# GpSimd's low parts wait for ScalarE's high part alone: one change in the experts part of a fused attention and product-key layer

## The chip, the core and the metric

The program runs on one core of a Trainium2 chip. The metric is the time on the device in microseconds (us), the median of several runs. The engines are named as in the profile: PE is TensorE, DVE is VectorE, ACT is ScalarE, POOL is GpSimd, SP is SyncE.

## What is computed

A layer of gated linear attention is followed by a product-key mixture of experts, each with a layer norm ahead and a residual. x has 2 x 4096 tokens of 256 numbers. The change lies in the second half only:

```python
q = jnp.einsum('bnd,de->bne', x, w_q)          # then a batch norm over all tokens
sim = jnp.einsum('pbnhd,hkpd->pbnhk', q, keys)  # two sides, 8 heads, 64 keys
sx, ix = jax.lax.top_k(sim[0], TOPK)
sy, iy = jax.lax.top_k(sim[1], TOPK)
all_scores = sx[..., :, None] + sy[..., None, :]     # 8 x 8 for each head
all_indices = ix[..., :, None] * NUM_KEYS + iy[..., None, :]
scores, pk = jax.lax.top_k(all_scores, TOPK)
indices = jnp.take_along_axis(all_indices, pk, axis=-1)   # of 4096 experts
h = jnp.einsum('bnd,bnhkd->bnhk', x, down_embed[indices])
h = jax.nn.softmax(scores, axis=-1) * gelu_new(h)
out = jnp.einsum('bnhk,bnhkd->bnd', h, up_embed[indices])
```

## The kernel before

The first part of the program (to about 1300 us) is the attention and the folding of the batch norm into the keys. The second is `experts`. It gathers nothing: PE multiplies all tokens with all 4096 experts, and a matrix of routing weights, zero but for the chosen experts, gates the result.

**Tiles.** The 8192 tokens are cut into 64 subtiles (m) of 128. An expert's number is split in a high half (128 values, `EHI`) and a low half (32 values, `ELO`), and the work of a subtile into 8 steps j (`AG` = 8). For the gates, a subtile's tokens are cut into 8 groups of 16, for the matmuls with the down table the 32 low values into 8 groups of 4.

**What happens to a subtile**, spread over several periods:

- PE: `sims` (scores against the keys, `ps_s`), `turn` (a transpose of the routing values), `hidden` (L1698 to L1700, x times the down table into `ps_h`), `weights` (L1712, products of one-hot pieces `uh` and `vl` into `ps_a`, the routing weights), `combine` (L1723 to L1725, gated values `gp` times the up table into the single bank `ps_o`).
- ACT: copies of scores (L1576), `gelu` of `ps_h` into `stage` (L1592), `high`, the float16 high part of the gated values, `gp[i][:, 0]` (L1601), decoding of routing values, the softmax's exp (L1542, which needs a table load, as the gelu after it does), `turned` (L1586, copies of routing values for the one-hot comparisons).
- DVE: the top-8 searches `largest`, `indices`, `best`, `places` (MAX8 and FIND_INDEX8), the one-hot comparison `marks` (L1799, tile `oh`), `normal` (L1805 and on), `experts_of` (L1817), the one-hot pieces for PE, `high_hot` (L1836, tile `uh`) and `low_hot` (L1839, L1841, L1842, tile `vl`), the `gate` (L1849: `stage` times `ps_a`, eight in a subtile), and `finish` (L1856, tile `ey`: `ps_o` and the residual).
- POOL: `sums` and `decode` (five short additions each, the helper `pairs`, L65 to L69), `lookup` in two halves (L1485, tile `ohc`), `routed` (L1490, L1491), and `low` (L1502): what the float16 rounding of the gated values left over, `gp[i][:, 1]`, also float16, from `stage` and `gp[i][:, 0]`.

**The order** is written out by hand. Each engine has a function `period`, called once a subtile, and `passes` runs it 64 times: twice in the code, 29 x 2 in a loop, four times in the code. `left` is the number of subtiles that are left, so that the last periods leave out the work for later subtiles. The engines meet through semaphores that count up for the whole part. The order of DVE's `period` (from L1886 on) decides where the pieces of this text stand. By gates, it is: gate 0, `finish` (m - 2), `largest`, `high_hot(m, 2)`; gate 1, eight `indices`, `low_hot(m, 2)`; gate 2, `experts_of`, three `indices`, `high_hot(m, 3)`; gate 3, five `indices`, `low_hot(m, 3)`; gate 4, `best` (eight MAX8 and L1788, tile `ex`), `high_hot(m + 1, 0)`; gate 5, `places`, `low_hot(m + 1, 0)`; gate 6, `normal`, `marks`, `high_hot(m + 1, 1)`; gate 7, `low_hot(m + 1, 1)`.

**The part that the change touches.** A gate j is followed by ACT's high part j, and that by POOL's low part j. Before the low part, POOL waits for `s_gp`, which the high part counts up. In the kernel before it also waits for a one-hot piece of DVE: for even j for `s_uh`, which `high_hot` counts up, for odd j for `s_oc`, which `low_hot` counts up. The piece is in each case the one that stands ahead of gate j + 1 in DVE's order (ahead of gate 0 of the next subtile for j = 7). The value of the low part doesn't depend on it. Between the low parts stand, in POOL's order, `lookup(m + 2, 0)` ahead of low part 0, `lookup(m + 2, 1)` and low part 1 behind it, then `sums(m + 3)`, `routed(m + 2)` behind low part 4 and `decode(m + 3)` behind low part 5.

PE's `combine(m, 0)` waits for all eight low parts of m (`s_gl`) and for `finish(m - 1)` (`s_y`), which frees the bank `ps_o`; it stands in PE's period m + 1, behind `hidden(m + 2, 1)`. ACT's first gelu of m + 1 waits for the low parts of m - 1, because they read `stage`. DVE's `gate` waits for `weights` (`s_a`), PE's `weights` for `low_hot` (`s_oc`) and for gates of two steps back (`s_g`), `normal` for ACT's exp (`s_exp`).

Of the kernel before, what the change touches and what calls it, by code (L numbers as in the profile page):

```python
# [21 lines left out]
NQ = 4  # L22
# [40 lines left out]
def pairs(eng, dst, a, b):  # L63

    eng.tensor_tensor(dst[:, :, 0:8], inner(a[:, :, 0], 8), b[:, :, 0:8], ALU.add)  # L65
    eng.tensor_tensor(dst[:, :, 8:12], inner(a[:, :, 1], 4), b[:, :, 0:4], ALU.add)
    for r in (2, 3):
        eng.tensor_tensor(dst[:, :, 8 + 2 * r:10 + 2 * r], inner(a[:, :, r], 2), b[:, :, 0:2], ALU.add)
    eng.tensor_tensor(dst[:, :, 16:20], a[:, :, 4:8], inner(b[:, :, 0], 4), ALU.add)  # L69
# [1228 lines left out]
def experts(nc, x1_dram, x2t_dram, out, stage, res):  # L1298
# [10 lines left out]
    with ExitStack() as ctx:  # L1309
# [6 lines left out]
        def sem(name):  # L1316
            return ctx.enter_context(nc.semaphore(name))
# [69 lines left out]
        s_uh = sem("e_uh")  # L1387
        s_oc = sem("e_oc")
# [10 lines left out]
        def reach(eng, sem_, n):  # L1399

            if not (isinstance(n, int) and n <= 0):
                eng.wait_ge(sem_, n)
# [9 lines left out]
        def passes(eng, period):  # L1412

            def body(it, first, left):
                for i in range(2):
                    period(it * 2 + i, it, i, first and i == 0, left - i)

            body(0, True, SUBTILES)
            with nc.Fori(1, SUBTILES // 2 - 2, engines=bass.OrderedEngineSet([eng.engine]), hint_back_edge=True) as it:
                body(it, False, SUBTILES)  # L1420
            body(SUBTILES // 2 - 2, False, 4)
            body(SUBTILES // 2 - 1, False, 2)
# [3 lines left out]
        @block.sync  # L1426
        def _(sp):
            def load_xs(m, i):
                reach(sp, s_simh, 2 * m - 2)
                sp.dma_start(xs[i][:].rearrange("p a c t -> p (a c t)"),  # L1430
                             x2t_v[:, bass.ds(m, 1), :, :].rearrange("p m k t -> p (m k t)")).then_inc(s_xs[i], 16)

            def load_xt(m, i):
                reach(sp, s_h, (m - 1) * AG)
                sp.dma_start(xt[i][:].rearrange("p a c t -> p (a c t)"),
                             x2t_v[:, bass.ds(m, 1), :, :].rearrange("p m k t -> p (m k t)")).then_inc(s_xt[i], 16)

            def load_x1(m, i):
                reach(sp, s_y, m - 1)
                sp.dma_start(x1[i][:], x1_v[:, bass.ds(m, 1), :].rearrange("p m e -> p (m e)")).then_inc(s_x1[i], 16)  # L1440

            def store(m, i):
                sp.wait_ge(s_y, m + 1)
                sp.dma_start(out[bass.ts(m, P), :], y[i][:]).then_inc(s_st, 16)

            load_xs(0, 0)
            load_xs(1, 1)
            load_xt(0, 0)
            load_xt(1, 1)
            load_xs(2, 0)  # L1450
            load_xs(3, 1)

            def period(m, it, i, first, left):
                if left > 4:
                    load_xs(m + 4, i)
                if left > 2:
                    load_xt(m + 2, i)
                load_x1(m, i)
                if not early(m):
                    store(m - 2, i)  # L1460

            passes(sp, period)
            store(SUBTILES - 2, 0)
            store(SUBTILES - 1, 1)
            sp.wait_ge(s_st, 16 * SUBTILES)

        @block.gpsimd
        def _(pool):
            def decode(m):

                pool.wait_ge(s_ij, m + 1)
                pairs(nc.gpsimd, code, ix[:], iy[:])
                pool.drain().then_inc(s_dec, 1)

            def sums(m):
                pool.wait_ge(s_big, m + 1)
                pairs(nc.gpsimd, cand, s8[:, 0:FH, :], s8[:, FH:QG, :])
                pool.drain().then_inc(s_sum, 1)

            def lookup(m, half):  # L1480
                if half == 0:
                    pool.wait_ge(s_oh, m + 1)
                    reach(pool, s_ec, m)
                hs = slice(half * FH // 2, (half + 1) * FH // 2)
                nc.gpsimd.tensor_tensor(ohc[:, hs], oh[:, hs], code[:, hs].rearrange("p h (o c) -> p h o c", o=1).broadcast_to(  # L1485
                    [P, FH // 2, TOPK, CAND]), ALU.mult).then_inc(s_ohc, 1)

            def routed(m):
                pool.wait_ge(s_part, m + 1)
                nc.gpsimd.tensor_tensor(rt[:, 3], pf[:].rearrange("p h k -> p (h k)"), rt[:, 2], ALU.subtract)  # L1490
                nc.gpsimd.tensor_tensor(rt[:, 1], ecode[:], el[:], ALU.subtract).then_inc(s_rt, 1)  # L1491

            def low(m, i, j, left):

                pool.wait_ge(s_gp, m * AG + j + 1)
                if left > 1 or j < 4:
                    if j % 2:
                        pool.wait_ge(s_oc, NQ * m + j // 2 + 3)
                    else:
                        pool.wait_ge(s_uh, NQ * m + j // 2 + 3)  # L1500
                ts = slice(j * 16, (j + 1) * 16)
                nc.gpsimd.tensor_tensor(gp[i][:, 1, :, ts], gh[i][:, j], gp[i][:, 0, :, ts], ALU.subtract).then_inc(s_gl, 1)  # L1502

            for k, value in enumerate((-(ELO - 1) / (2.0 * ELO), ROUNDER, -ROUNDER, -ROUNDER * ELO)):
                nc.gpsimd.memset(shift[:, k:k + 1], value)
            pool.drain().then_inc(s_shift, 1)
            sums(0)
            decode(0)
            lookup(0, 0)
            lookup(0, 1)  # L1510
            sums(1)
            routed(0)
            decode(1)
            lookup(1, 0)
            lookup(1, 1)
            sums(2)
            routed(1)
            decode(2)

            def period(m, it, i, first, left):  # L1520
                if left > 2:
                    lookup(m + 2, 0)
                low(m, i, 0, left)
                if left > 2:
                    lookup(m + 2, 1)
                low(m, i, 1, left)
                if left > 3:
                    sums(m + 3)
                for j in range(2, AG):
                    low(m, i, j, left)  # L1530
                    if j == 4 and left > 2:
                        routed(m + 2)
                    if j == 5 and left > 3:
                        decode(m + 3)

            passes(pool, period)
# [476 lines left out]
```

## Time and profile before

| | us |
|---|---|
| median of 3 runs | 3138.71 (3137.57 to 3141.53) |
| the profiled execution, its own time | 3139.71 |
| its span, first to last instruction | 3137.9 |
| PE busy, of the span | 2863.2 (91%) |
| DVE busy | 2765.1 (88%) |
| ACT busy | 1719.9 (55%) |
| POOL busy | 1942.6 (62%) |

The span is what the trace covers; the execution's time has 1.8 us more around it. An engine's busy time is a mean over both parts of the program. The experts part runs from about 1300 us to the end and there, from 1500 us on, each subtile takes 28.35 us. Times in the rows count from the span's start.

### The profile page before, as it was taken

The page shows a single profiled execution, that of the slowest core. Times are in us where ns is not written, and L with a number is a line of the kernel's source. Part 1 is how long each engine was busy: PE and PEld are TensorE (multiplying, and loading weights), DVE is VectorE, ACT ScalarE, POOL GpSimd, SP SyncE. Part 2 cuts the span into 40 slices and gives each one's busy share as a digit, 9 for nine tenths or more (in the row PEclk, how much of TensorE's full clock was granted, in tenths as well). Part 3 has the DMA queues.
Part 4 walks back from the last instruction along what each step waited for, and adds up shares of the span by engine and source line. Part 5 has one row for each costly group of instructions (what it writes and reads, how often), then busy time and mean ns, then how long its engine had stood idle before and what let it go on. Part 6 is the DMA issues. An engine that isn't in the chain of part 4 may idle for free.

```text
span 3137.9 us, 104485 instructions
## 1 busy us (share of the span) xinstructions
PE 2863.2 (91%) x39235; PEld 2081.7 (66%) x39235; DVE 2765.1 (88%) x8398; ACT 1719.9 (55%) x2871; POOL 1942.6 (62%) x2324
## 2 busy tenths in 40 slices
PE   5888888888888866599999999999999999999999
PEld 2334344433443335378888888888888888888888
DVE  4788989888998857699999999999999999999996
ACT  3333334333333313376777777776777677767774
POOL 4898999999999840255555555555555555555554
PEclk8899999998999987799999999999999999999999
DMA  4233332233232212000000000000000000000000
GB/s 153 84 98 97 104 93 92 89 97 101 93 105 89 84 50 87 18 16 21 23 23 18 21 23 23 18 20 23 23 23 17 22 23 23 18 21 23 23 15 16
DMA packets 118542, 157.29 MB, mean 50 GB/s; under 512 B 15168, under 2 KB 82656, under 8 KB 117568
## 3 DMA queue, kind: packets, MB, share of 16 engines
q1 hardware_dynamic: 118208, 152.10, 15.6%
q8 instruction: 300, 4.92, 0.7%
q14 instruction: 34, 0.28, 0.0%
HBM read 105.92 MB, written 33.55 MB: 44 GB/s over the span
## 4 chain that ended last, share of the span: by engine, by line
PE 56%; DVE 2%; issue 1%; ACT 0%; DVEq 0%; POOL 0%; POOLq 0%
PE ps_h L1698 7%; PE ps_a L1712 7%; PE ps_o L1723 7%; PE ps_o L1725 7%; PE ps_o L1724 7%; PE ps_h L1700 7%; PE ps_h L1699 7%; PE ps_s L1677 5%; PE ps_s L1674 1%; DVE i L1778 0%; DVE stage L1849 0%; DVE uh L1836 0%; DVEq L1840 0%; PE ps_s L1686 0%; DVE vl L1839 0%
## 5 line engine op out<-in xcount | busy, mean ns | idle before, releaser
L1502 POOL TENSOR_TENSOR gp<-stage,gp 128x512 f16<-128x512 f32 x512 | 593.4, 1159 | 861.8 <-DVE uh L1836 496.1
L1698 PE MATMUL ps_h<-ext,down_t 128*128 128x128 f16 x4096 | 719.2, 220 | 10.7 <-ACT stage L1592 10.7
L1699 PE MATMUL ps_h<-ext,down_t 128*128 128x128 f16 x4096 | 717.7, 220 | 0.0
L1700 PE MATMUL ps_h<-ext,down_t 128*128 128x128 f16 x4096 | 717.6, 220 | 0.0
L404 POOL TENSOR_TENSOR prod<-state,q_s 128x512 f32<-128x512 f32 x512 | 643.3, 1268 | 92.0 <-DVE state L708 91.3
L873 PE MATMUL o_ps<-prod,red 128*128 128x512 f32 x1024 | 567.6, 639 | 107.3 <-DVE og L638 105.4
L1592 ACT ACTIVATE stage<-ps_h,scl 128x512 f32<-128x512 f32 x512 | 350.1, 684 | 457.3 <-PE ps_h L1700 450.9
L1723 PE MATMUL ps_o<-up_s,gp 128*128 128x256 f16 x2048 | 558.3, 273 | 7.4 <-POOL gp L1502 3.9
L1725 PE MATMUL ps_o<-up_s,gp 128*128 128x256 f16 x2048 | 558.4, 273 | 0.0
L1724 PE MATMUL ps_o<-up_s,gp 128*128 128x256 f16 x2048 | 558.3, 273 | 0.0
L708 DVE TENSOR_TENSOR_SCAN state<-fb,carry,kv 128x512 f32<-128x512 f32 x320 | 402.2, 1271 | 48.4 <-POOL prod L404 38.0
L1698 PEld LDWEIGHTS ps_h<-ext,down_t 128*128 128x128 f16 x4096 | 402.5, 98 | 45.6 <-ACT stage L1592 10.7
L1699 PEld LDWEIGHTS ps_h<-ext,down_t 128*128 128x128 f16 x4096 | 402.9, 98 | 29.5 <-issue 0.6
L1849 DVE SCALAR_TENSOR_TENSOR stage<-ps_a,scl,stage 128x512 f32<-128x512 f32 x512 | 382.4, 747 | 33.6 <-PE ps_a L1712 33.4
L1700 PEld LDWEIGHTS ps_h<-ext,down_t 128*128 128x128 f16 x4096 | 403.0, 98 | 0.0
L1601 ACT ACTIVATE gp<-stage 128x512 f16<-128x512 f32 x512 | 319.8, 625 | 71.0 <-DVE stage L1849 71.0
L873 PEld LDWEIGHTS o_ps<-prod,red 128*128 128x128 f32 x1024 | 195.6, 201 | 231.2 <-DVE og L638 85.4
L1836 DVE TENSOR_TENSOR uh<-iota,rtt 128x2048 f16<-128x2048 f16 x256 | 314.9, 1230 | 0.2
L693 DVE TENSOR_TENSOR kv<-vb,k_s 128x512 f32<-128x512 f32 x320 | 216.6, 680 | 84.1 <-PE vb L865 77.9
L1586 ACT ACTIVATE rtt<-rtf 128x1024 f16<-128x1024 f16 x256 | 268.2, 1048 | 0.0
L1712 PEld LDWEIGHTS ps_a<-vl,uh 64*128 64x128 f16 x16384 | 221.7, 93 | 57.9 <-issue 53.0
L1712 PE MATMUL ps_a<-vl,uh 64*128 64x32 f16 x16384 | 247.2, 173 | 4.2 <-DVE vl L1842 4.2
(225 smaller groups left out, 5400.7 us busy)
## 6 DMA issues: line engine op xcount, KB each, us to landing
v_d<-v_dram SPq DMA_DIRECT2D x192, 256.0 KB
v_s<-v_p SPq DMA_DIRECT2D x192, 64.0 KB, 2.0
x_in<-in_L_attn_x SPq DMA_DIRECT2D x16, 512.0 KB, 3.8
v_dram<-v_f SPq DMA_DIRECT2D x16, 512.0 KB, 3.0
x_res<-in_L_attn_x SPq DMA_DIRECT2D x16, 512.0 KB, 5.9
x2t_dram<-x2t SPq DMA_DIRECT2D x16, 512.0 KB, 3.4
x_dram<-x SPq DMA_DIRECT2D x16, 512.0 KB, 4.2
exs<-x2t_dram SPq DMA_DIRECT2D x64, 128.0 KB, 2.1
```

Of the source, the lines that this page charges most:

```text
L404: nc.gpsimd.tensor_tensor(prod[:, u % NPROD, :], state[:, u % NS, :], q_s[b][:, u // D, :], ALU.mult).then_inc(s_prod, 1)
L708: nc.vector.tensor_tensor_scan(state[:, u % NS, :], fb[:], made, carry[b][:, u:u + 1], ALU.mult, ALU.add).then_inc(s_scan, 1)
L873: nc.tensor.matmul(o_ps[:], red[:, u % D, :], prod[:, u % NPROD, :], start=u % D == 0, stop=u % D == D - 1).then_inc(s_red, 1)
L1502: nc.gpsimd.tensor_tensor(gp[i][:, 1, :, ts], gh[i][:, j], gp[i][:, 0, :, ts], ALU.subtract).then_inc(s_gl, 1)
L1698: nc.tensor.matmul(out_k, down_t[:, 0, c, l, :], xt[i][:, 0, c, :], start=c == 0, stop=False)
L1699: nc.tensor.matmul(out_k, down_t[:, 0, c, l, :], xt[i][:, 1, c, :], start=False, stop=False)
L1700: last = nc.tensor.matmul(out_k, down_t[:, 1, c, l, :], xt[i][:, 0, c, :], start=False, stop=c == EG - 1)
L1712: last = nc.tensor.matmul(ps_a[c % 2 * 2 + b][:, p, :], uh[c][rows, p, :], vl[c][rows, part, p, :], start=part == 0, stop=part == 1)
L1723: nc.tensor.matmul(ps_o[:, 0:E], gp[i][:, 0, l, :], up_s[:, 0, l, :], start=l == 0, stop=False)
L1724: nc.tensor.matmul(ps_o[:, 0:E], gp[i][:, 0, l, :], up_s[:, 1, l, :], start=False, stop=False)
L1725: last = nc.tensor.matmul(ps_o[:, 0:E], gp[i][:, 1, l, :], up_s[:, 0, l, :], start=False, stop=l == ELO - 1)
L1849: nc.vector.scalar_tensor_tensor(gh[i][:, j], ps_a[j % 4][:].rearrange("p n l -> p l n"), scl[:, 8:9], gh[i][:, j], ALU.mult, ALU.mult).th ...
```

## The change

Five lines go. The low part waits for the high part alone. No instruction that computes is added, removed or moved, and no other engine's code changes. `left` stays in the signature of `low`, unused. In the kernel before the condition holds for all low parts but those for j = 4 to 7 of the last subtile.

```diff
             def low(m, i, j, left):
 
                 pool.wait_ge(s_gp, m * AG + j + 1)
-                if left > 1 or j < 4:
-                    if j % 2:
-                        pool.wait_ge(s_oc, NQ * m + j // 2 + 3)
-                    else:
-                        pool.wait_ge(s_uh, NQ * m + j // 2 + 3)
                 ts = slice(j * 16, (j + 1) * 16)
                 nc.gpsimd.tensor_tensor(gp[i][:, 1, :, ts], gh[i][:, j], gp[i][:, 0, :, ts], ALU.subtract).then_inc(s_gl, 1)
```

## Rows read from the trace of the kernel before

**Rows 1.** By stretch: us; busy PE, PEld, DVE, ACT, POOL; clock; DMA share, GB/s.
```profile
2008.64:2036.99 28.35, 28.35 (x563) 24.74 (x562) 26.63 (x107) 20.11 (x35) 14.64 (x23) 1.00 0.07 21
```

**Rows 2.** Timeline of DVE, one period: start, duration, tiles [idle before, releaser].
```profile
2008.64 0.75 DVE L1849 SCALAR_TENSOR_TENSOR stage<-ps_a,scl,stage 128x512 f32<-128x512 f32 x1 [0.43 <-PE ps_a L1712]
2009.31 0.48 DVE L1856 SCALAR_TENSOR_TENSOR ey<-ps_o,scl,ex 128x256 f32<-128x256 f32 x1
...
2011.74 1.22 DVE L1836 TENSOR_TENSOR uh<-iota,rtt 128x2048 f16<-128x2048 f16 x1
...
2015.31 0.54 DVE L1839 TENSOR_TENSOR vl<-iotav,rtt 128x512 f16<-128x512 f16 x1
...
2017.26 1.48 DVE L1817 TENSOR_REDUCE ecode<-ohc 128x64 f32<-128x1280 f32 x1
...
2020.36 0.75 DVE L1849 SCALAR_TENSOR_TENSOR stage<-ps_a,scl,stage 128x512 f32<-128x512 f32 x1
2021.99 0.42 DVE L1839 TENSOR_TENSOR vl<-iotav,rtt 128x512 f16<-128x512 f16 x1
2022.48 0.43 DVE L1841 TENSOR_TENSOR vl<-vl,rtt 128x512 f16<-128x512 f16 x1
2022.83 0.42 DVE L1842 TENSOR_TENSOR vl<-vl,rtt 128x512 f16<-128x512 f16 x1
2023.16 0.74 DVE L1849 SCALAR_TENSOR_TENSOR stage<-ps_a,scl,stage 128x512 f32<-128x512 f32 x1
...
2024.64 0.23 DVE L1788 TENSOR_TENSOR ex<-top 128x64 f32<-128x64 f32 x1
...
2026.02 0.75 DVE L1849 SCALAR_TENSOR_TENSOR stage<-ps_a,scl,stage 128x512 f32<-128x512 f32 x1
2027.87 0.41 DVE L1839 TENSOR_TENSOR vl<-iotav,rtt 128x512 f16<-128x512 f16 x1
...
2029.04 0.74 DVE L1849 SCALAR_TENSOR_TENSOR stage<-ps_a,scl,stage 128x512 f32<-128x512 f32 x1
2030.27 0.22 DVE L1805 TENSOR_REDUCE rs<-ex 128x8 f32<-128x64 f32 x1 [0.49 <-ACT ex L1542]
...
2031.61 1.49 DVE L1799 TENSOR_TENSOR oh<-posh,iotac 128x1280 f16<-128x1280 f16 x1
...
2034.15 0.74 DVE L1849 SCALAR_TENSOR_TENSOR stage<-ps_a,scl,stage 128x512 f32<-128x512 f32 x1
2034.81 0.94 DVE L1839 TENSOR_TENSOR vl<-iotav,rtt 128x512 f16<-128x512 f16 x1
```

**Rows 3.** Timelines of ACT and POOL in that period, and one hand-over near the end.
```profile
2021.14 0.63 ACT L1601 ACTIVATE gp<-stage 128x512 f16<-128x512 f32 x1 [0.25 <-DVE stage L1849]
...
2028.60 1.28 ACT L1542 ACT_TABLE_LOAD   x1
...
2014.15 1.41 POOL L1485 TENSOR_TENSOR ohc<-oh,code 128x640 f32<-128x640 f16 x1
...
2034.31 1.16 POOL L1502 TENSOR_TENSOR gp<-stage,gp 128x512 f16<-128x512 f32 x1 [2.84 <-DVE uh L1836]
...
3103.03 0.62 ACT L1601 ACTIVATE gp<-stage 128x512 f16<-128x512 f32 x1
...
3103.72 1.16 POOL L1502 TENSOR_TENSOR gp<-stage,gp 128x512 f16<-128x512 f32 x1 [1.55 <-ACT gp L1601]
```

**Rows 4.** Timelines of DVE and POOL, a low part issued during a `vl`.
```profile
3062.13 0.98 DVE L1839 TENSOR_TENSOR vl<-iotav,rtt 128x512 f16<-128x512 f16 x1
3063.18 1.22 DVE L1841 TENSOR_TENSOR vl<-vl,rtt 128x512 f16<-128x512 f16 x1
...
3062.79 1.33 POOL L1502 TENSOR_TENSOR gp<-stage,gp 128x512 f16<-128x512 f32 x1
```

**Rows 5.** Timeline of PE, the start of a combination.
```profile
2012.64 0.27 PE L1723 MATMUL ps_o<-up_s,gp 128*128 128x256 f16 x1
```

**Rows 6.** Busy time by stretch (columns of group 1), around a pause of PE.
```profile
1354.00:1366.00 12.00, 9.62 (x168) 8.43 (x166) 11.73 (x47) 7.10 (x12) 7.93 (x8) 0.86 0.01 2
```

## The prediction

> **What bounds the kernel now.** I read the busy time by stretch first. In one subtile period of the experts part PE is busy for all of the 28.35 us at full clock, and DVE for 26.63 us of them [rows 1]. PE sets the pace, DVE is close behind, ACT and POOL have room. So a change on POOL can gain almost nothing here: what it touches is not what ends last. The question is whether it costs DVE more than DVE has left.
>
> The timeline of DVE says how much that is. In a period it waits 0.43 us for PE ahead of the first gate. `rs` starts 1.23 us after the gate in front of it, of which 0.67 is the gate's own step (from one gate's start to the next instruction's, as 2008.64 to 2009.31 shows), so 0.56 is waiting for ACT's `ex`. And there is a third loss that is no idle time: `vl` L1839 takes 0.41 to 0.42 us when POOL is quiet, 0.94 in one place and 0.54 in another [rows 2]. In the first place a low part of 1.16 us started 0.50 us ahead of it, so that 0.66 us of it were left; DVE lost 0.52. In the second, POOL's lookup of 1.41 us was about to end, and DVE lost 0.12 [rows 2, 3]. So a DVE instruction with two SBUF inputs that starts while POOL works loses **what is left of POOL's instruction less 0.14 us**. Gates read one input from PSUM and take 0.74 to 0.76 us, also with a low part beside them [rows 2, 3]. That is what the old waits do: each lets a low part go when a one-hot piece has ended and a gate is next, which it doesn't hurt.
>
> DVE alone thus needs 28.35 - 0.43 - 0.56 - 0.52 - 0.12 = 26.7 us per period. **Its room is 1.65 us.** Not all of the waits need to be recoverable: when DVE is late PE's and ACT's results lie ready, so here they are.
>
> **What the change does.** No instruction moves on any engine; eight waits per subtile go. A low part then starts when ACT's high part is done: gate 0.75, 0.03 to ACT, high part 0.63, 0.07 to POOL [rows 2, 3] (gate at 2020.36 and high part at 2021.14; high part at 3103.03 and low part at 3103.72). From a gate's start that is 1.48 us, and the low part ends at 2.64. I take this for every gate, since once DVE is late ACT has its earlier pieces behind it (it is busy 20.1 of 28.35 us, rows 1); the exception is the high part behind gate 6. Against it stand the two-input pieces behind each gate, by their distance from its start [rows 2]:
>
> - gate 0: `uh` at 3.10. Low part 0 is over, but POOL's second lookup stands behind it in program order and now moves up: from 2.60 (issued just before the low part ends) to 4.01. Left 0.91, loss 0.77.
> - gate 1: low part and `vl` just touch; gate 2: 1.39 us of reduction (the rest of a 1.48 us instruction) and three index searches lie between. Near 0, in the last item.
> - gate 3: `vl` at 1.63. Left 1.01, loss 0.87.
> - gate 4: `ex` (a two-input subtraction) at 1.48, just when the low part starts. Loss 1.02; if `ex` wins, `uh` right behind it pays about the same.
> - gate 5: `vl` at 1.85. Left 0.79, loss 0.65.
> - gate 6: between high parts 5 and 6 ACT has two table loads of 1.28 us [rows 3] and three more pieces, about 3.9 us in all, so the low part comes near 2.35 us behind the gate and finds `oh` running (from 2.01, as the wait of 0.56 is gone, to 3.50). For such a case there is a row: a low part issued at 3062.79 during a `vl` took 1.33 us and ended 1.01 after that `vl`; the next two-input piece, issued 0.07 us behind the `vl`, took 1.22 instead of 0.43 [rows 4]. So POOL waits for the piece that runs, and then goes ahead of the next one. `uh`, issued 0.08 before `oh` ends, loses 1.01 + 0.08 - 0.14 = 0.95. (Were the low part at 1.48, `oh` would lose 0.50: the other bound.)
> - gate 7: the low part at 1.48 finds L1841 running (1.15 to 1.58), and L1842, issued at 1.49, pays 1.01 + 0.09 - 0.14 = 0.96.
> - the ten short additions of `sums` and `decode` now come among the `vl` pieces of gates 1 and 5. Bounds 0 and their whole length of some 2.5 us; with low part 1 I take 0.25, since they are short against the 0.14 that is free each time.
>
> Sum 5.5 us. The room is 1.65, so DVE becomes the bound with **26.7 + 5.5 = 32.2 us per period**, in place of 28.35.
>
> The trace says 0.14 us of each overlap is free, and that POOL doesn't always wait for a DVE piece in full. The Trainium skill (SBUF — State Buffer, "SBUF: two separate sides") calls the shared port pair an exclusive lock, held for the whole instruction, on which the other side fully blocks, for DVE operations with two SBUF inputs against a GpSimd operation that reads SBUF. It speaks against this change too; with full blocking the six large losses would be 0.84 us more per period, and the sum some 51 us more. The row decides, and I keep 0.14.
>
> **The whole.** DVE has its full load in 61 periods (m = 0 to 60), as `left` in the code says. I take all of them at the 28.35 us of the one read [rows 1]: 61 x (32.2 - 28.35) = +234.9. Off that goes, once, PE's head start: PE begins the combination with `ps_o` at 2012.64 and could do so 0.1 us after DVE has freed that bank at 2009.79 (`ey`) [rows 2, 5], so 2.75 us of DVE's lateness are free. The last periods have light DVE loads, PE sets the pace there, no change. In all **+232 us**. The profiled execution took 3139.7 us, the median of the runs is 3138.7, a difference of no weight here: 3371 us. PE waits some 3.9 us per period, in one place, for `ey`. Bounds: with `oh` for `uh` behind gate 6, and the items for gates 0 and 4 a third smaller, 31.2 us per period; with full blocking 33.1. That is 3310 to 3426, **the likeliest case's own range**.
>
> **Rivals.**
> - *Only low parts that start first cost something; caught behind a DVE piece they let the next one pass.* Then gates 6 and 7 cost nothing: 30.3 us per period, 61 x 1.95 - 2.75 = +116, 3255 us. The event of its kind speaks against it [rows 4]. Chance 0.11.
> - *The pauses of PE drop its clock.* From 1354 to 1366 us, around such a pause, PE was busy 9.62 of 12 us and its granted clock 0.86, a mean of stretches at 1.2 and at 2.4 GHz [rows 6], which is some 1.7 us of work lost. PE would need 28.35 + 1.7 = 30.05 us, still under 32.2: that is why it costs nothing in my sum. If the slower stretch lies where DVE waits for PE, 1.7 us per period come on top: 3475. Chance 0.07.
> - *No change.* The losses stay under 1.65 us, because lows and pieces drift apart. Four losses of the first kind come to 3.3 us already. 3138, chance 0.05.
> - *Faster.* DVE wins every race, POOL pays. Then DVE even loses the 0.52 us that it pays now; that tells only where DVE sets the pace, in the first two periods and in the last ones: about 6 us, 3132. It decides from the point where a low part no longer delays a two-input piece; the 0.94 us of `vl` [rows 2] stand against that. Chance 0.03.
>
> **The numbers.** Mine has 0.74. Range 3250 to 3430: it holds the likeliest case with its bounds, and the first rival. A measurement of this kernel can tell about 0.2%, 6 us, from no change. Faster by more 0.03, within it 0.05, slower 0.92.
>
> **What would show it.** Right: the gates of one subtile stand 32.2 us behind those of the one before; DVE's busy share in such a period is over 97%, PE's near 88%, with one pause of 3 to 4 us ahead of the combination L1723; POOL waits for ACT alone; L1839 takes 0.8 us in the mean, L1842 0.65, `ex` L1788 1.2, L1841 stays at 0.43, and gates stay at 0.75. Wrong: PE still without a pause; POOL's low parts longer than 1.4 us in the mean, while DVE's pieces keep their lengths (DVE wins); `uh` and L1842 behind gates 6 and 7 at their old lengths (first rival); gates that wait for `ps_a` (the clock).

## The result, and the profile after

The changed kernel takes 3266.95 us, median of 4 runs (3264.84 to 3269.24), against 3138.14 us before: 1.0407 times as long, 95% interval 1.0393 to 1.0421, or +129 us. Forecast was +232 us, with a range that begins at 3250: the way came out, and so did the bound and the price of most overlaps; two terms of the sum missed, and the size came to little more than half.

Busy time by stretch, the columns of [rows 1]; first one subtile period, then 43 of them. For the kernel before the second stretch has PE at 1300.00 and DVE at 1220.16.

```profile
2062.02:2092.39 30.37, 28.51 (x562) 24.75 (x562) 29.54 (x109) 19.88 (x35) 18.91 (x23) 1.00 0.07 19
...
1600.00:2900.00 1300.00, 1226.03 (x24081) 1062.41 (x24080) 1265.03 (x4576) 849.67 (x1497) 808.56 (x937) 0.99 0.07 20
```

PE is no longer busy all the time, DVE has gone up from 94% to 97%. The busy share of POOL grew as well, though its work is the same: some of its instructions are now longer, as they contain time in which they wait for a piece of DVE.

The waits in that stretch of 1300 us (engine, line, waited for: us in total, times, longest):

```profile
POOL gp L1497 <- ACT gp L1596: 484.0, 256, 2.6
ACT gp L1596 <- DVE stage L1844: 376.2, 257, 2.5
PEld ps_o L1718 <- POOL gp L1497: 80.2, 43, 2.1
PE ps_o L1718 <- DVE ey L1851: 74.0, 43, 2.0
```

The low parts wait for ACT alone; ACT waits for DVE's gates; and PE has one pause per subtile, 43 of up to 2.0 us, ahead of the combination. No row of this view has DVE waiting: it sets the pace.

The timeline of DVE in that period, to be held against [rows 2] (the lines after the change have numbers 5 lower, L1834 is the `vl` piece that was L1839, L1831 `uh`, L1837 the last `vl` piece, L1844 the gate):

```profile
2062.02 0.75 DVE L1844 SCALAR_TENSOR_TENSOR stage<-ps_a,scl,stage 128x512 f32<-128x512 f32 x1
...
2065.13 1.56 DVE L1831 TENSOR_TENSOR uh<-iota,rtt 128x2048 f16<-128x2048 f16 x1
...
2069.03 0.49 DVE L1834 TENSOR_TENSOR vl<-iotav,rtt 128x512 f16<-128x512 f16 x1
...
2075.74 1.28 DVE L1834 TENSOR_TENSOR vl<-iotav,rtt 128x512 f16<-128x512 f16 x1
...
2079.26 0.23 DVE L1783 TENSOR_TENSOR ex<-top 128x64 f32<-128x64 f32 x1
2079.49 2.09 DVE L1831 TENSOR_TENSOR uh<-iota,rtt 128x2048 f16<-128x2048 f16 x1
...
2083.36 1.06 DVE L1834 TENSOR_TENSOR vl<-iotav,rtt 128x512 f16<-128x512 f16 x1
...
2087.05 1.49 DVE L1794 TENSOR_TENSOR oh<-posh,iotac 128x1280 f16<-128x1280 f16 x1
2088.46 2.18 DVE L1831 TENSOR_TENSOR uh<-iota,rtt 128x2048 f16<-128x2048 f16 x1
...
2091.71 0.43 DVE L1836 TENSOR_TENSOR vl<-vl,rtt 128x512 f16<-128x512 f16 x1
2092.05 0.42 DVE L1837 TENSOR_TENSOR vl<-vl,rtt 128x512 f16<-128x512 f16 x1
2092.39 0.75 DVE L1844 SCALAR_TENSOR_TENSOR stage<-ps_a,scl,stage 128x512 f32<-128x512 f32 x1
```

And POOL's:

```profile
2061.67 1.44 POOL L1497 TENSOR_TENSOR gp<-stage,gp 128x512 f16<-128x512 f32 x1 [2.48 <-ACT gp L1596]
2063.07 1.41 POOL L1485 TENSOR_TENSOR ohc<-oh,code 128x640 f32<-128x640 f16 x1
2064.44 1.16 POOL L1497 TENSOR_TENSOR gp<-stage,gp 128x512 f16<-128x512 f32 x1
2065.56 2.40 POOL L1485 TENSOR_TENSOR ohc<-oh,code 128x640 f32<-128x640 f16 x1
...
2075.59 1.16 POOL L1497 TENSOR_TENSOR gp<-stage,gp 128x512 f16<-128x512 f32 x1 [2.61 <-ACT gp L1596]
2079.26 1.24 POOL L1497 TENSOR_TENSOR gp<-stage,gp 128x512 f16<-128x512 f32 x1 [2.52 <-ACT gp L1596]
...
2087.65 1.91 POOL L1497 TENSOR_TENSOR gp<-stage,gp 128x512 f16<-128x512 f32 x1 [1.85 <-ACT gp L1596]
...
2092.04 1.45 POOL L1497 TENSOR_TENSOR gp<-stage,gp 128x512 f16<-128x512 f32 x1 [2.48 <-ACT gp L1596]
```

Read two of them together. The low part of 2075.59 ends at 2076.75, 1.01 us behind the start of `vl` at 2075.74, and that piece takes 1.28 us in place of 0.41. The lookup of 2065.56 is issued while `uh` runs; it takes 2.40 instead of 1.41, so here it is POOL that waits.

A loss is the length of a two-input piece less its length in a stretch where POOL is quiet (`uh` 1.20 to 1.23, `vl` 0.41, L1837 0.42), each a mean over the subtiles from 1600 to 2900 us:

| behind gate | piece | forecast, us | measured, us |
|---|---|---|---|
| 0 | `uh` | 0.77 | 0.38 |
| 1 | `vl`, and short additions | 0.25 with those of gate 5 | 0.08 + 0.06 |
| 3 | `vl` | 0.87 | 0.88 |
| 4 | `ex` or `uh` | 1.02 | 0.87 (`uh`) |
| 5 | `vl`, and short additions | 0.65 | 0.66 + 0.06 |
| 6 | `uh` | 0.95 | 0.96 |
| 7 | L1837 | 0.96 | 0.00 |
| sum | | 5.5 | 3.95 |

Gate 0 of m = 20 and of m = 50 lie 30 periods of **30.40 us** apart. Less 3.95 that leaves 26.45 us for DVE alone. The change costs 61 x (30.40 - 28.35) = 125 us, and the spans differ by 129.5.

### The profile page after: what moved, and what is told of

The parts are those of the page before. It is cut to its first block, busy times and chain, and to the rows that moved or that the text cites. A ratio compares the mean times of both kernels' runs of the same rounds, so it can differ in the third digit from the quotient of the medians.

```text
span 3267.4 us, 103977 instructions
## 1 busy us (share of the span) xinstructions
PE 2884.5 (88%) x39235; PEld 2093.3 (64%) x39235; DVE 2948.5 (90%) x8398; ACT 1707.3 (52%) x2871; POOL 2199.0 (67%) x2324
## 4 chain that ended last, share of the span: by engine, by line
DVE 44%; DVEq 9%; issue 5%; PE 2%; ACT 0%; POOL 0%; POOLq 0%
DVE uh L1831 9%; DVE stage L1844 8%; DVEq L1835 6%; DVE i L1773 6%; DVE vl L1834 5%; DVE s L1764 3%; DVE ecode L1812 3%; DVE pos L1787 2%; DVE vl L1836 2%; DVE vl L1837 1%; DVE top L1781 1%; DVEq L1782 1%; DVE ey L1851 1%; DVEq L1801 1%; DVE pf L1806 0%
## 5 line engine op out<-in xcount | busy, mean ns | idle before, releaser
L1497 POOL TENSOR_TENSOR gp<-stage,gp 128x512 f16<-128x512 f32 x512 | 664.1, 1297 | 735.0 <-ACT gp L1596 727.1
L1831 DVE TENSOR_TENSOR uh<-iota,rtt 128x2048 f16<-128x2048 f16 x256 | 450.1, 1758 | 0.2
L1844 DVE SCALAR_TENSOR_TENSOR stage<-ps_a,scl,stage 128x512 f32<-128x512 f32 x512 | 379.3, 741 | 9.1 <-PE ps_a L1707 9.1
L1718 PEld LDWEIGHTS ps_o<-up_s,gp 128*128 128x128 f16 x2048 | 200.9, 98 | 135.6 <-POOL gp L1497 115.2
```

Source lines behind the costliest of these rows:

```text
L1718: nc.tensor.matmul(ps_o[:, 0:E], gp[i][:, 0, l, :], up_s[:, 0, l, :], start=l == 0, stop=False)
L1831: nc.vector.tensor_tensor(split(uh[c][:]), whole(iota), along(c, 0, EHI), ALU.is_equal).then_inc(s_uh, 1)
L1844: nc.vector.scalar_tensor_tensor(gh[i][:, j], ps_a[j % 4][:].rearrange("p n l -> p l n"), scl[:, 8:9], gh[i][:, j], ALU.mult, ALU.mult).th ...
```

## The experiments

The theory, as it stood then: the period is the longer of PE's 28.35 us and DVE's 26.5 us plus the losses of its two-input pieces. The rivals: that early low parts cost time by their place in POOL's order, whatever they meet; that a piece of DVE that follows closely on another always passes ahead of POOL. There are eight kernels, each held against the kernel before. The kernels named keep and drop have its line numbers; late_1842_x1 and no_read are built on the kernel after, with their own.

### The two terms that missed: `late_1842_x1`

Behind gate 7 the low part is issued at 2092.04 and L1837 (L1842 of the kernel before) at 2092.05. Instead of losing 0.96 us the piece lost nothing, and the low part took 1.45 us. The kernel after, with one memset of a single column of a spare tile (its declaration isn't shown) in front of that piece:

```diff
+                if c == 1:
+                    for k in range(1):
+                        nc.vector.memset(spare[:, k:k + 1], 0.0)
                 nc.vector.tensor_tensor(split(vl[c][:, 1]), split(vl[c][:, 1]), along(c, 3, ELO), ALU.mult).then_inc(s_oc, 1)
```

> The kernel after the change with one memset of a single column (0.06 us) on DVE between L1836 and L1837 of the low_hot behind gate 7 (and of no other). It tests the term that failed: behind gate 7 the low part is issued 0.01 us ahead of the last vl piece, and that piece lost nothing. Theory (who comes first by a small lead wins, and the piece lost only because its lead was enough for DVE): issued 0.06 us later, the piece comes behind the low part and loses 0.9 us: period 31.4, 61 x 1.0 = +61 us, 3328 us. Rival (a piece that follows closely on another of DVE's always goes ahead of POOL): only the memset's own 0.06 us per period, +4 us, 3271 us.

Measured: 3355.42 us, 1.0689 times before (1.0671 to 1.0706), 88 us above the kernel after. Timeline of DVE, then of POOL, behind gate 7 (L1841 is the late piece):

```profile
2125.05 1.41 DVE L1841 TENSOR_TENSOR vl<-vl,rtt 128x512 f16<-128x512 f16 x1
2125.07 0.06 DVE L1840 MEMSET spare<- 128x1 f32 x1
```

```profile
2125.03 1.15 POOL L1498 TENSOR_TENSOR gp<-stage,gp 128x512 f16<-128x512 f32 x1 [2.49 <-ACT gp L1597]
2126.14 1.59 POOL L1486 TENSOR_TENSOR ohc<-oh,code 128x640 f32<-128x640 f16 x1
2127.87 1.15 POOL L1498 TENSOR_TENSOR gp<-stage,gp 128x512 f16<-128x512 f32 x1
2128.98 1.41 POOL L1486 TENSOR_TENSOR ohc<-oh,code 128x640 f32<-128x640 f16 x1
```

The piece now lost 1.00 us and the low part nothing. The starts in the records stand about as close as before (0.02 us now, 0.01 then); what has changed is that the memset, which the records let end at 2125.13, is between this piece and the one that runs. And more came back than I had expected: the low part ends earlier, so do the first lookup and low part 0, and the second lookup is issued at 2128.98, ahead of the `uh` of 2129.49, which loses 0.81 instead of 0.38. That is the forecast's term for gate 0 (0.77). With both terms the losses are 5.35 us, and the period is 31.84; the theory's sum is 26.45 + 0.06 + 5.35 = 31.86. Both misses of the forecast hung on this one close race. The rival (DVE's next piece always passes, 3271 us) is out.

### Does it take reading? `no_read`

```diff
-                nc.gpsimd.tensor_tensor(gp[i][:, 1, :, ts], gh[i][:, j], gp[i][:, 0, :, ts], ALU.subtract).then_inc(s_gl, 1)
+                nc.gpsimd.tensor_tensor(gp[i][:, 1, ELO - 1, ts], gh[i][:, j, ELO - 1], gp[i][:, 0, ELO - 1, ts], ALU.subtract)
+                nc.gpsimd.memset(gp[i][:, 1, 0:ELO - 1, ts], 0.0).then_inc(s_gl, 1)
```

> No wait on one-hot pieces, as after the change, but POOL computes only one of the 32 slices of each low part and fills the other 31 with zeros by a memset, which reads nothing (so the low half of the gated values is left out of the result but for that slice). Theory, if it is reading through the shared port that collides: the pieces of DVE keep their lengths whenever they stand, uh 1.22 and vl 0.42 us, but for the overlaps with the short subtraction, and PE sets the pace: 3138 to 3145 us. If a write alone collides too, the losses stay in proportion to the memset's length against 1.16 us: 3190 to 3267 us. Rival (order and semaphores, no collision): no change against the kernel after, 3267 us, with the memset in the same places.

Measured: 3136.33 us, 0.9992 times before (0.9982 to 1.0003); period 28.35. Timelines of DVE and of POOL behind gate 3:

```profile
2018.80 0.40 DVE L1835 TENSOR_TENSOR vl<-iotav,rtt 128x512 f16<-128x512 f16 x1
```

```profile
2018.64 0.22 POOL L1497 TENSOR_TENSOR gp<-stage,gp 128x16 f16<-128x16 f32 x1 [3.10 <-ACT gp L1597]
2018.80 0.51 POOL L1498 MEMSET gp<- 128x496 f16 x1
```

The memset stands over the whole `vl` piece, which keeps its 0.40 us; had it cost like a low part, 0.37 us would be lost (0.51 - 0.14). Nor did DVE win a race here, for then the memset would have grown, and it has the same 0.51 us in the mean over all of the stretch from 1600 to 2900 us:

```profile
L1498 POOL MEMSET gp<- 128x496 f16 x367 | 186.9, 509 | 0.0
```

The whole loss of the change is gone, with the semaphores and the order unchanged. One limit: the memset is shorter than the subtraction (0.51 against 1.16), so this run also has less POOL work. That rows like the one above show no loss on either side speaks for reading as the condition, as the Trainium skill has it (SBUF — State Buffer, "SBUF: two separate sides"), which names a GpSimd operation that reads SBUF as the other side.

### Where the waits are needed: `keep_34`, `keep_3456`, `keep_34567`

Each keeps the old waits for the low parts in its name only (shown for keep_3456):

```diff
-                if left > 1 or j < 4:
+                if j in (3, 4, 5, 6) and (left > 1 or j < 4):
```

> The old waits stay for low parts 3 and 4 of a subtile, the other six are gone. Theory (a low part that stands before or behind a two-input piece of DVE costs DVE the time of the overlap, and DVE sets the pace): after the change the vl piece behind gate 3 lost 0.87 us and the uh piece behind gate 4 another 0.87, of 3.9 us in all. Both come back, DVE needs 30.40 - 1.74 = 28.66 us per period, still more than PE's 28.35: 61 x 0.31 = +19 us over the kernel before, 3157 us, and vl behind gate 3 and uh behind gate 4 at their old 0.42 and 1.23 us. Rival (the low parts' lateness or earliness as such, or POOL's queue, sets the pace, not the overlaps): two of eight waits give back two eighths of 129 us, 3235 us.

Measured: 3170.83 us, 1.0100 times before (1.0084 to 1.0117), 14 us over the theory's 3157 and 64 under the rival's 3235. The two pieces are at 0.40 and 1.23, as expected. But low part 5 now has low part 4 and `routed` close ahead of it on POOL, comes 1.82 us behind gate 5, just as `vl` starts (1.86), and takes its turn behind it: `vl` loses nothing, L1841 0.80 and L1842 0.11, where `vl` lost 0.66:

```profile
2010.46 1.46 POOL L1502 TENSOR_TENSOR gp<-stage,gp 128x512 f16<-128x512 f32 x1
...
2010.49 0.41 DVE L1839 TENSOR_TENSOR vl<-iotav,rtt 128x512 f16<-128x512 f16 x1
2010.97 1.22 DVE L1841 TENSOR_TENSOR vl<-vl,rtt 128x512 f16<-128x512 f16 x1
```

Losses 2.37, sum 28.8, period 28.84.

> The old waits stay for low parts 3, 4, 5 and 6, those for 0, 1, 2 and 7 are gone. Theory of the overlaps: 0.87 + 0.87 + 0.66 + 0.96 us come back, 0.52 (the vl piece behind gate 7, as before the change) comes on top, DVE needs 27.6 us per period and PE sets the pace again: 3138 us, the same as before, with the 0.38 us loss of uh behind gate 0 still to be seen and hidden. Rival (all early low parts cost something): half of 129 us stays, 3203 us.

Measured: 3269.87 us, 1.0411 times before (1.0394 to 1.0428): no better than the kernel after, and neither number came out. Timelines of DVE and of POOL behind gate 7:

```profile
2089.92 0.74 DVE L1849 SCALAR_TENSOR_TENSOR stage<-ps_a,scl,stage 128x512 f32<-128x512 f32 x1
2090.58 1.29 DVE L1839 TENSOR_TENSOR vl<-iotav,rtt 128x512 f16<-128x512 f16 x1
2091.95 1.22 DVE L1841 TENSOR_TENSOR vl<-vl,rtt 128x512 f16<-128x512 f16 x1
2093.09 1.63 DVE L1842 TENSOR_TENSOR vl<-vl,rtt 128x512 f16<-128x512 f16 x1
```

```profile
2090.43 2.46 POOL L1502 TENSOR_TENSOR gp<-stage,gp 128x512 f16<-128x512 f32 x2 [0.32 <-issue]
2092.85 1.59 POOL L1485 TENSOR_TENSOR ohc<-oh,code 128x640 f32<-128x640 f16 x1
```

Low part 6, held back, and low part 7, free, stand back to back, and the lookup behind them. POOL and DVE take turns, one instruction each, and all three pieces lose: 0.88, 0.80 and 1.21 us. With `uh` behind gate 0 (0.81) and some 0.2 of small ones it is 3.90; the sum of 30.35 agrees with the period of 30.41. So the formula held and my list of losses had been wrong: I had taken them as belonging to single low parts.

> As keep_3456, with the wait of low part 7 kept too. In keep_3456 the low part 6 stood beside gate 7 and low part 7, free to go, came right behind it, with the lookup behind that: POOL had an instruction waiting for the port at every vl piece behind gate 7, which took 1.29, 1.22 and 1.63 us. Theory (it is this back-to-back queue on POOL that made keep_3456 as slow as the kernel after): with low part 7 held back the three pieces take 0.94, 0.43 and 0.42 us, DVE needs under 28.35 us, 3139 us. Rival (the early low parts 0, 1 and 2 cost it): near 3270 us as keep_3456.

Measured: 3143.20 us, 1.0012 times before (1.0002 to 1.0022), period 28.35. One more wait brings back 127 us. Behind gate 7:

```profile
2038.72 1.29 DVE L1839 TENSOR_TENSOR vl<-iotav,rtt 128x512 f16<-128x512 f16 x1
2040.09 0.42 DVE L1841 TENSOR_TENSOR vl<-vl,rtt 128x512 f16<-128x512 f16 x1
2040.43 0.42 DVE L1842 TENSOR_TENSOR vl<-vl,rtt 128x512 f16<-128x512 f16 x1
```

The cascade is gone, though `vl` takes 1.29, not the 0.94 that I wrote. Losses 1.84, sum 28.3, just under PE's 28.35. Low parts 0, 1 and 2 free cost 5 us, as `uh` behind gate 0 loses its 0.76 in DVE's room. If each early low part cost its share by its place in the order, three of eight would cost 48 us.

### How large the room is: `drop_3`, `drop_34`, `more_dve_x3`

The first two take from the kernel before only the waits in their names. The third leaves all of POOL's waits and makes DVE's work longer.

> The kernel before, with the wait taken from low part 3 alone. Theory (period = the longer of PE's 28.35 us and DVE's 26.5 us plus the losses of its two-input pieces): the kernel before has losses of 0.52 and 0.12 us; low part 3 adds 0.87 us on the vl piece behind gate 3. DVE then needs 28.0 us, PE still sets the pace: 3139 us, with the vl piece at 1.28 us in the profile. Rival (every early low part costs time): +129/8 = +16 us, 3155 us.

> The kernel before, with the waits taken from low parts 3 and 4. Theory: the losses are 0.52 + 0.12 + 0.87 (vl behind gate 3) + 0.87 (uh behind gate 4) = 2.38 us, DVE needs 28.85 us per period and sets the pace by 0.5 us: 61 x 0.5 = +30 us, 3169 us. Rival (two eighths of the whole): +32 us as well, so it is the pair with drop_3 that tells: the theory has 0 and +30, the rival +16 and +32.

Measured: drop_3 3147.36 us, 1.0029 times before (1.0019 to 1.0039); drop_34 3197.72 us, 1.0185 (1.0168 to 1.0202). Taking one wait costs 9 us, taking two 59. That is far from even shares, as the theory has it, but both are above its numbers of 0 and 30. The losses behind gates 3 and 4 are 0.89 and 0.87, for 0.87 each expected. The rest is behind gate 7, where `vl` loses 0.88 in place of 0.53: DVE no longer waits for `ex`, `uh` comes 0.65 us sooner behind gate 6, the last addition of `decode` is caught behind it, and low part 6 starts 0.51 us behind gate 7 instead of 0.16. Sums 26.45 + 1.97 = 28.42 and 26.45 + 2.85 = 29.30; periods 28.45 and 29.32.

The edit of more_dve_x3 (the spare tile's declaration isn't shown):

```diff
+                if c < 3:
+                    nc.vector.tensor_tensor(split(spare[:]), iota[:, 0:96].rearrange("p (o b d) -> p o b d", o=1, d=DUP).broadcast_to(
+                        [P, CP, 96 // DUP, DUP]), along(c, 0, 96), ALU.is_equal)
+                    dve.drain()
                 nc.vector.tensor_tensor(split(uh[c][:]), whole(iota), along(c, 0, EHI), ALU.is_equal).then_inc(s_uh, 1)
```

> The kernel before with three needless comparisons on DVE per period, each with its result in a spare tile, ahead of high_hot 0, 1 and 2: 128x1536 values, some 0.87 us and a drain of 0.07 each. It asks how much room DVE has without touching POOL. Theory: DVE needs 26.5 + 0.64 of losses + 2.8 = 29.9 us, 1.6 over PE's 28.35: 61 x 1.6 = +95 us, 3234 us. If DVE's room were larger than 1.2 us (the 1.65 of the prediction), 0.4 us per period less: 3208 us. Rival (DVE is not what sets the pace in the kernel after): near 3139 us.

Measured: 3264.98 us, 1.0400 times before (1.0379 to 1.0421). That is 31 us above the theory's 3234. Groups of instructions by line, from 1600 to 2900 us (busy us, mean ns, idle before); L1838 is the added comparison:

```profile
L1838 DVE TENSOR_TENSOR spare<-iota,rtt 128x1536 f16<-128x1536 f16 x129 | 124.5, 965 | 0.2
```

The comparison takes 0.965 us and not the 0.87 that I had scaled, 1.04 with its drain. 26.45 + 0.74 of losses + 3.12 = 30.31; the period is 30.33. With DVE's work made longer and POOL's waits all in place, the kernel is as slow as with them gone: DVE's length is what counts.

Six kernels with periods from 28.45 to 31.84 us agree with 26.45 us plus the losses (and what was added) within 0.06 us; 26.45 was fixed by the kernel after, which is none of them. The losses are read from each trace, so this shows where the time goes, not that a loss can be foretold.

## Why the prediction was right or wrong

- **PE bound, DVE close behind, the change turns it round: right.** PE's share in the period is 28.51 of 30.37 us (94%; forecast was 88%, at the longer period), DVE's 97%, and the one pause of PE, up to 2.0 us where 3.9 were forecast, stands ahead of the combination. It ends with `ey` (2063.16); low part 7, which the combination needs too, had ended 0.05 us earlier.
- **Price of an overlap, what is left of POOL's instruction less 0.14 us: right.** Gates 3 and 5 give 0.88 and 0.66 for 0.87 and 0.65. The rule of the Trainium skill (SBUF — State Buffer, "SBUF: two separate sides"), an exclusive lock for the whole instruction, agrees in that the later side waits, but the 0.14 us that stay free show in these rows too (1.01 us left and 0.88 lost, 0.79 left and 0.66 lost).
- **Behind gate 6, the low part caught during `oh`, `uh` pays: right** (0.96 for 0.95). The first rival said that this costs nothing; `uh` at 2.18 us is against it. Its other half came true: behind gate 7 the piece did pass.
- **Behind gate 7 the step failed.** The prediction took one row in which POOL was issued 0.39 us before the next piece (3062.79 and 3063.18) and applied it where the two were issued within 0.01 us. L1837 went first: 0.00 in place of 0.96. late_1842_x1 shows that the loss hangs on this race.
- **Behind gate 0 the term was mis-sized**, 0.38 for 0.77. The step had POOL free for low part 0. In fact POOL still had low part 7 (to 2063.11) and the first lookup (to 2064.48) ahead of it, so low part 0 ended 0.47 us into `uh`, and the second lookup waited for `uh`. Of the queue I had counted what stands behind the low part and not what stands ahead.
- **Behind gate 4** `ex` won the close race and `uh` paid 0.87, where I took 1.02; short additions 0.20 with `vl` behind gate 1, for 0.25. DVE alone needs 26.45 us and not 26.7, mostly because `oh` stands 1.81 us behind gate 6 once `ex` is early, where I had 2.01. Most of that was a loss in the kernel before that the prediction's list left out: `pf` and the cast `posh` stood beside the additions of `decode`, and are 0.08 us shorter each where POOL is quiet. First before, then after:

```profile
2030.85 0.31 DVE L1811 SCALAR_TENSOR_TENSOR pf<-ex,rs 128x64 f32<-128x64 f32 x1
2031.25 0.28 DVE L1796 CAST posh<-pos 128x64 f16<-128x64 uint32 x1
...
2086.46 0.23 DVE L1806 SCALAR_TENSOR_TENSOR pf<-ex,rs 128x64 f32<-128x64 f32 x1
2086.78 0.20 DVE L1791 CAST posh<-pos 128x64 f16<-128x64 uint32 x1
```

- The sum: losses that are 1.5 us smaller and a base that is 0.25 us smaller make up the 1.8 us by which the period is shorter than forecast: 61 x 1.8 = 110 us of the 232. Some 7 us went the other way, 4 of them in small differences ahead of the first gate, in the first periods and at the end, and these:
- **The head start of PE, 2.75 us once, was wrong.** At the start of m = 61 the kernel before has no head start either: its PE waits 1.53 us ahead of the combination for low part 7, which in that kernel waits for DVE's last `vl`. This row of its timeline of PE shows it; nothing was left to gain.

```profile
3060.52 0.28 PE L1723 MATMUL ps_o<-up_s,gp 128*128 128x256 f16 x1 [1.53 <-POOL gp L1502]
```

- **The clock: no cost from 1600 to 2900 us, as in the sum.** It was 0.99 there, with PE's pauses of up to 2.0 us. In m = 61, where PE sets the pace, it did cost something: behind a pause of 3.65 us PE's clock was 0.93 over the period, against 1.00 before. PE was busy 1.26 us longer with the same work, and the period is 1.1 us longer. Busy time by stretch, before and after:

```profile
3059.09:3083.28 24.19, 22.76 (x502) 20.80 (x503) 21.92 (x28) 15.68 (x28) 15.44 (x13) 1.00 0.04 13
...
3186.88:3212.19 25.31, 24.02 (x502) 21.35 (x503) 21.24 (x28) 15.77 (x28) 15.90 (x13) 0.93 0.04 13
```

- **No change, and faster: out.** DVE does not win all races. But no_read shows how near "no change" was: it needs only that POOL doesn't read.
- **That the time lies in the range is in part luck.** The sum's own bounds were 3310 to 3426, and 3267 lies below them. The range began at 3250 only so that it held the first rival's 3255, and the runs don't show that rival: it frees gates 6 and 7 and leaves gate 0 at 0.77, where gates 7 and 0 came out low and gate 6 paid. Of the signs, DVE's 97%, the first `vl` piece at 0.8 us in the mean, the short L1841 and the gates came true; the last `vl` piece (0.45 for 0.65 us) and `ex` (0.23 for 1.2) did not.

## What to carry to other kernels

A wait that has no data behind it can be what keeps two engines apart that share a port: ask what runs beside the instruction once the wait is gone, and price each overlap by the time that is left of the one that came first. Such losses don't belong to single instructions: a delay on one engine shifts all that is queued behind it, and two instructions issued back to back can cost three pieces, as keep_3456 shows. Where a forecast has two instructions issued within less than 0.1 us of each other, take the term as open, with both ends in the range.

## What was not expected of the hardware

With both engines queued behind each other, POOL and DVE took turns, and a POOL instruction issued 0.15 us or more ahead of DVE's next piece went first. In closer races the lead alone does not decide. Issued 0.01 us ahead, POOL went second when DVE's piece was queued right behind a running one; issued 0.03 us ahead in keep_34, it went second too, with DVE's index search ahead of the piece still running (to 2010.57). It went first at 0.02 us, when a memset of 0.06 us stood between: 0.42 against 1.42 us for the same piece, and with what follows from it 88 us for the whole kernel. And in drop_3 it went first with no lead at all, when its own instruction before was still running (L66, to 2061.98), and `oh` took 1.57 us for 1.49:

```profile
2061.72 0.26 POOL L66 TENSOR_TENSOR code<-ix,iy 128x32 f32<-128x32 f32 x1
2061.94 0.23 POOL L68 TENSOR_TENSOR code<-ix,iy 128x16 f32<-128x16 f32 x1
...
2061.94 1.57 DVE L1799 TENSOR_TENSOR oh<-posh,iotac 128x1280 f16<-128x1280 f16 x1
```

What exactly decides in such a case (the moment of the request, or which engine's instruction is just ending) these runs don't tell.
